# Edge counting by half partitions in a graph network: spans of 20 targets, and work moved between VectorE and ScalarE

### Which function is being tuned?

```python
def gat_conv(x, src, dst, W, a_src, a_dst, bias, H, C, n):
    h = (x @ W).reshape(n, H, C)
    s_src = (h * a_src).sum(-1)
    s_dst = (h * a_dst).sum(-1)
    e = jax.nn.leaky_relu(s_src[src] + s_dst[dst], NEG_SLOPE)
    ...
x_norm = layer_norm(x, norm_g, norm_b)
out1 = gat_conv(x_norm, src, dst, W1, a_src1, a_dst1, b1, H1, C1, N)   # 4 heads of 192
out2 = gat_conv(out1, src, dst, W2, a_src2, a_dst2, b2, H2, C2, N)     # 2 heads of 96
```

### Which lines change?

Each group's counts are made for the two halves of the partitions apart: each half has a window of 20 targets and a base of its own. TensorE multiplies 64 rows by 200 columns, twice per chunk, into two banks. VectorE loads two bases and adds twice. VectorE also makes the source row of the last chunk, ScalarE those of the other three. ScalarE normalises the rows, with `x_shift` = -mean x rstd, which VectorE now finds per tile in the first stage. W2 is loaded in the first stage.

```diff
+HALVES = 2
+ROWS = P // HALVES
-WIN = 40
+WIN = 20
 KEYS = T * WIN
...
+        def bank_pair(g):
+            return ps_c[:, g % 2 * HALVES:(g % 2 + 1) * HALVES, :]
...
                 sp.dma_start(wu[:, :, :], a["Wu"][0:D, :].rearrange("(k p) n -> p k n", p=P)).then_inc(wu_in, 16)
+                sp.dma_start(w2[:, :, :], a["W2"].rearrange("(k p) n -> p k n", p=P)).then_inc(keep["w2_in"], 16)
...
+                def normalise(t):
+                    act.wait_ge(scale_ready, t + 1)
+                    if t >= 2:
+                        act.wait_ge(turned, t - 1)
+                    nc.scalar.activation(x0[t % 2][:, :], acc[:, t, :], ACT.Identity, bias=x_shift[:, t:t + 1],
+                                         scale=rstd[:, t, 0:1]).then_inc(x0_ready, 1)
...
                 def sources(hot_s, g, signal, count):
-                    for c in range(CHUNK):
+                    for c in range(CHUNK - 1):
...
-                    every = hot_s[:, :, :].rearrange("p c n -> p (c n)")
+                    every = hot_s[:, 0:CHUNK - 1, :].rearrange("p c n -> p (c n)")
...
+                        if slot == 3 and t + 1 < T:
+                            normalise(t + 1)
...
-                def pair_products(b, out):
+                def pair_products(b, out, halves):
+                    n = P // halves
                     for c in range(CHUNK):
-                        last = nc.tensor.matmul(out[:, 0:KEYS], hot_src[b][:, c, :], hot_key[b][:, c, :],
-                                                start=(c == 0), stop=(c == CHUNK - 1))
+                        for half in range(halves):
+                            rows = slice(half * n, (half + 1) * n)
+                            last = nc.tensor.matmul(out[:, half, 0:KEYS], hot_src[b][rows, c, :],
+                                                    hot_key[b][rows, c, :], start=(c == 0),
+                                                    stop=(c == CHUNK - 1))
...
-                        if g >= RING:
-                            pe.wait_ge(pairs_added, g - RING + 1)
-                        pair_products(g % RING, ps_c[:, g % RING, :]).then_inc(pairs_ready, 1)
+                        if g >= 2:
+                            pe.wait_ge(pairs_added, HALVES * (g - 1))
+                        pair_products(g % RING, bank_pair(g), HALVES).then_inc(pairs_ready, 1)
...
-                def key_columns(hot_k, g):
+                def key_columns(hot_s, hot_k, g):
+                    nc.vector.tensor_scalar(hot_s[:, CHUNK - 1, :], column_ids[:, 0:P],
+                                            src_r[:, ds(g * CHUNK + (CHUNK - 1), 1)], None, ALU.is_equal)
                     for c in range(CHUNK):
                         last = nc.vector.tensor_scalar(hot_k[:, c, :], column_ids[:, :],
                                                        keys[:, ds(g * CHUNK + c, 1)], None, ALU.is_equal)
...
-                def normalise(t):
+                def find_scale(t):
                     dve.wait_ge(std_ready, t + 1)
                     nc.vector.reciprocal(rstd[:, t, :], std[:, :]).then_inc(dve_step, 1)
                     dve.wait_ge(dve_step, step.up())
                     nc.vector.tensor_tensor(again[:, t:t + 1], std[:, 0:1], rstd[:, t, 1:2], ALU.mult)
-                    if t >= 2:
-                        dve.wait_ge(turned, t - 1)
-                    nc.vector.tensor_scalar(x0[t % 2][:, :], acc[:, t, :], mean_var[:, t, 0:1], rstd[:, t, 0:1],
-                                            ALU.subtract, ALU.mult).then_inc(x0_ready, 1)
+                    nc.vector.scalar_tensor_tensor(out=x_shift[:, t:t + 1], in0=mean_var[:, t, 0:1], scalar=-1.0,
+                                                   in1=rstd[:, t, 0:1], op0=ALU.mult, op1=ALU.mult)\
+                        .then_inc(scale_ready, 1)
...
-                        if more and slot == 2:
-                            normalise(t + 1)
+                        if more and slot == 1:
+                            find_scale(t + 1)
...
-                        base = dve.value_load(base_i[0:1, ds(g, 1)], min_val=0, max_val=NP - WIN)
+                        base = [dve.value_load(base_i[0:1, ds(half * LISTED + g, 1)], min_val=0, max_val=NP - WIN)
+                                for half in range(HALVES)]
                         dve.wait_ge(pairs_ready, g + 1)
-                        if g >= 1:
-                            dve.wait_ge(pairs_added, g)
-                        add_pairs(base, ps_c[:, g % RING, :]).then_inc(pairs_added, 1)
+                        for half in range(HALVES):
+                            if g + half >= 1:
+                                dve.wait_ge(pairs_added, HALVES * g + half)
+                            add_pairs(base[half], bank_pair(g), half).then_inc(pairs_added, 1)
...
@@ graph_attention
-                sp.dma_start(w2[:, :, :], a["W2"].rearrange("(k p) n -> p k n", p=P)).then_inc(w2_in, 16)
...
-                act.wait_ge(shift_found, 1)
...
-                nc.vector.scalar_tensor_tensor(out=x_shift[:, :], in0=x_mean[:, :, 0], scalar=-1.0, in1=x_rstd[:, :, 0],
-                                               op0=ALU.mult, op1=ALU.mult).then_inc(shift_found, 1)
```

More of the change, by code:

```diff
@@ L123, in edges_and_projection @@
         group_hi = sb("group_hi", [P, LISTED])
[L124 to L127, removed]
+        lo = sb("lo", [LISTED, HALVES])
+        hi = sb("hi", [LISTED, HALVES])
+        too_wide = sb("too_wide", [LISTED, HALVES])
+        BASES = HALVES * LISTED
+        bases = sb("bases", [LISTED, BASES + 1])
+        base_i = sb("base_i", [1, BASES + 1], I32)
         RING = 4
@@ L143, in edges_and_projection @@
         std = sb("std", [P, 2])
+        x_shift, w2 = keep["x_shift"], keep["w2"]
         again = sb("again", [P, T])
@@ L182, in edges_and_projection @@
         x0_ready = sem("x0_ready")
+        scale_ready = sem("scale_ready")
         b_spread = sem("b_spread")
@@ L298, in _ @@
                 roots(0)
+                normalise(0)
                 take_turned(x0_t[0], 1)
@@ L311, in _ @@
                 act.wait_ge(pairs_ready, GROUPS)
-                wide = act.value_load(base_i[0:1, LISTED:LISTED + 1], min_val=0, max_val=LISTED)
+                wide = act.value_load(base_i[0:1, BASES:BASES + 1], min_val=0, max_val=BASES)
                 with act.If(wide > 0):
@@ L328, in _ @@
                 nc.tensor.transpose(ps_c[0:LISTED, 0, P:2 * P], group_hi[:, :], ident[:, :]).then_inc(range_turned, 1)
-                pe.wait_ge(base_found, 2)
-                nc.tensor.matmul(ps_c[:, 1, 0:LISTED + 1], ones[0:LISTED, :], bases[:, :], start=True,
+                pe.wait_ge(base_found, HALVES + 1)
+                nc.tensor.matmul(ps_c[:, 1, 0:BASES + 1], ones[0:LISTED, :], bases[:, :], start=True,
                                  stop=True).then_inc(base_spread, 1)
-                def pair_products(b, out):
+                def pair_products(b, out, halves):
+                    n = P // halves
                     for c in range(CHUNK):
-                        last = nc.tensor.matmul(out[:, 0:KEYS], hot_src[b][:, c, :], hot_key[b][:, c, :],
-                                                start=(c == 0), stop=(c == CHUNK - 1))
+                        for half in range(halves):
[3 more added lines that the diff above has]
+                                                    stop=(c == CHUNK - 1))
                     return last
@@ L387, in _ @@
                             turn(t + 1)
-                wide = pe.value_load(base_i[0:1, LISTED:LISTED + 1], min_val=0, max_val=LISTED)
+                wide = pe.value_load(base_i[0:1, BASES:BASES + 1], min_val=0, max_val=BASES)
                 with pe.If(wide > 0):
@@ L394, in _ @@
                             pe.wait_ge(gen_src, w * GROUPS + g + 1)
-                            pair_products(0, ps_c[:, 0, :]).then_inc(gen_pairs, 1)
+                            pair_products(0, bank_pair(0), 1).then_inc(gen_pairs, 1)
             @block.vector
@@ L413, in _ @@
                 dve.wait_ge(range_turned, 1)
-                nc.vector.tensor_reduce(lo[:, :], ps_c[0:LISTED, 0, 0:P], AX_X, ALU.min).then_inc(dve_step, 1)
-                nc.vector.tensor_reduce(hi[:, :], ps_c[0:LISTED, 0, P:2 * P], AX_X, ALU.max).then_inc(dve_step, 1)
+                turned_ends = ps_c[0:LISTED, 0, 0:2 * P].rearrange("g (e s p) -> g e s p", e=2, s=HALVES)
+                nc.vector.tensor_reduce(lo[:, :], turned_ends[:, 0, :, :], AX_X, ALU.min).then_inc(dve_step, 1)
+                nc.vector.tensor_reduce(hi[:, :], turned_ends[:, 1, :, :], AX_X, ALU.max).then_inc(dve_step, 1)
                 dve.wait_ge(dve_step, step.up(3))
@@ L419, in _ @@
                 nc.vector.tensor_tensor(hi[:, :], hi[:, :], lo[:, :], ALU.subtract).then_inc(dve_step, 1)
-                nc.vector.tensor_scalar(bases[:, 0:LISTED], ident[0:LISTED, 0:LISTED], lo[:, 0:1], None,
-                                        ALU.mult).then_inc(base_found, 1)
```

(53 more changed lines are left out.)

### What does the profiler show before the change?

One profiled execution on the slowest core, in us unless ns is written; L12 is line 12 of the kernel. 1 busy time (PEld: TensorE's weight loads), 2 busy tenths in 40 slices (PEclk: granted clock), 3 DMA queues, 4 the chain that ended last, 5 costly groups with the idle time before them and its releaser, 6 DMA issues.

```text
span 1481.7 us, 24287 instructions
## 1 busy us (share of the span) xinstructions
PE 1272.8 (86%) x7020; PEld 1125.1 (76%) x7021; DVE 895.7 (60%) x1791; ACT 502.6 (34%) x1008; POOL 565.1 (38%) x474
## 2 busy tenths in 40 slices
PE   5867777869999779899999994689799999999992
PEld 3433344459999568579999994688799999999992
DVE  5887897967885987357784553234254544444443
ACT  5777871147774176232111110011111111111110
POOL 4000000000000000670007765988888880663872
PEclk9999998989999989799999997789899999999996
DMA  5577300101100020585239967667666762563799
GB/s 201 191 293 294 146 1 22 39 34 36 38 1 1 1 71 17 176 304 181 107 117 392 369 206 252 200 200 238 219 211 218 223 217 95 189 194 126 193 245 317
DMA packets 102694, 243.49 MB, mean 164 GB/s; under 512 B 11681, under 2 KB 45355, under 8 KB 101868
## 3 DMA queue, kind: packets, MB, share of 16 engines
q1 hardware_dynamic: 67532, 137.78, 27.6%
q10 hardware_dynamic: 26784, 73.36, 13.9%
q0 software_dynamic: 8320, 31.63, 7.5%
HBM read 156.53 MB, written 86.19 MB: 164 GB/s over the span
## 4 chain that ended last, share of the span: by engine, by line
PE 44%; POOL 6%; DMA 5%; issue 3%; DVE 1%; POOLq 0%; ACTq 0%; DVEq 0%; SPq 0%; ACT 0%
PE banks L1579 24%; PE banks L1598 12%; POOL w_lo L1449 4%; DMA raw<-in_gWu 3%; PE banks L1566 3%; PE banks L1533 2%; POOL w_hi L1433 1%; PE banks L1587 1%; PE banks L1551 1%; DMA raw<-in_gWd 1%; DMA w_hi<-y_dram,place_i 1%; DMA y_dram<-y 0%; PE banks L1542 0%; POOL w_hi L1497 0%; DVE x_lo L1840 0%
## 5 line engine op out<-in xcount | busy, mean ns | idle before, releaser
L1449 POOL TENSOR_TENSOR w_lo<-raw,w_hi 128x768 fp32r<-128x768 f32 x162 | 302.9, 1870 | 175.4 <-PE banks L1579 88.0
L1579 PE MATMUL banks<-w_hi,x_hi 128*128 (+1 forms) x828 | 298.4, 360 | 49.1 <-POOL w_lo L1449 41.4
L1703 ACT CAST x_hi<-banks 128x384 fp32r<-128x384 f32 x140 | 67.2, 480 | 655.3 <-issue 208.2
L1579 PE MATMUL banks<-w_lo,x_hi 128*128 (+1 forms) x828 | 285.4, 345 | 0.0
L1579 PE MATMUL banks<-w_hi,x_lo 128*128 (+1 forms) x828 | 284.7, 344 | 0.0
L865 PE MATMUL banks_a<-h,weights 128*128 128x194 f32 (+1 forms) x1200 | 185.2, 316 | 26.9 <-DVE weights L1009 26.3
L865 PEld LDWEIGHTS banks_a<-h,weights 128*128 128x128 f32 x1200 | 182.7, 195 | 33.1 <-DVE weights L1009 28.4
L1579 PEld LDWEIGHTS banks<-w_hi,x_hi 128*128 128x128 f32 x828 | 160.6, 194 | 51.3 <-issue 49.8
L1579 PEld LDWEIGHTS banks<-w_lo,x_hi 128*128 128x128 f32 x828 | 161.1, 195 | 0.0
L1579 PEld LDWEIGHTS banks<-w_hi,x_lo 128*128 128x128 f32 x828 | 160.5, 194 | 0.1
L1433 POOL TENSOR_SCALAR w_hi<-raw 128x768 fp32r<-128x768 f32 x162 | 144.0, 889 | 3.7 <-DMA raw<-in_sWu 3.6
(11 more groups left out here) (256 smaller groups left out, 2047.5 us busy)
## 6 DMA issues: line engine op xcount, KB each, us to landing
list_dram<-h SPq DMA_DIRECT2D x5, 4656.0 KB, 13.9
x_row<-list_dram ACTq DMA_DIRECT2D x52, 388.0 KB, 3.8
raw<-in_gWg SPq DMA_DIRECT2D x96, 192.0 KB, 2.7
raw<-in_gWu SPq DMA_DIRECT2D x96, 192.0 KB, 3.3
raw<-in_gWd SPq DMA_DIRECT2D x48, 384.0 KB, 3.2
y_dram<-y ACTq DMA_DIRECT2D x48, 384.0 KB, 3.5
y_dram<-h SPq DMA_DIRECT2D x5, 1536.0 KB, 17.2
shift_rows<-shift_dram SPq DMA_DIRECT2D x6, 1280.0 KB, 5.8
```

The lines of the kernel that those rows point to most:

```text
L1449: nc.gpsimd.tensor_tensor(w_lo[:, b, q * D:(q + 1) * D], r, hi.bitcast(F32), ALU.subtract).then_inc(piece_cut, 1)
L1579: last = nc.tensor.matmul(ps[:, 0:I], rows[b][:, k, :], piece(buffer, w, k, which * I, I), start=(k == 0 and m == 0), stop=(k == KD - 1 an ...
L1703: nc.scalar.copy(x_hi[b][:, 3 * part:3 * part + 3, :], ps_x[:, 0:I]).then_inc(x_hi_ready, 1)
```

### How fast was the old version?

| | |
|---|---|
| time, median of 3 | 1485.05 us (1480.93 to 1487.87) |
| profiled execution | 1483.44 us, span 1481.7 us |
| first stage | from 0 to about 222 us of the span |
| VectorE busy, 120 to 160 us and 160 to 200 us | 33.08 and 35.02 us of 40 |
| ScalarE busy, the same stretches | 31.07 and 33.41 us of 40 |
| TensorE busy, the same stretches | 28.48 and 30.79 us of 40 |
| share of the DMA engines in use, the same | 0.77 and 0.04 |
| tile of rows from one `bn_stats` to the next | 20.82 us (from 127.24 us), 18.44 us (from 168.87 us to 187.31 us) |

### What did the forecast say?

The prediction took VectorE to set the pace in the first stage, with a second base load per group as the remaining cost: 1485 + 40 (loads) - 5 (normalisation) - 5 (earlier next stage) = 1515 us, range 1468 to 1548.

### Faster or slower?

Run time went up by 3.9%.

The kernel after takes 1539.84 us (median of 4 runs, 1538.70 to 1543.26) against 1484.44 us before: a ratio of 1.0386, 95% interval 1.0351 to 1.0420. It is slower by about 55 us. The profiled execution took 1539.19 us with a span of 1537.4 us.

What follows compares the result with a forecast made beforehand.

Steps and rivals of the forecast that it cites:

- One load is the gap between the dot products and the add: First stage, VectorE: the add starts 0.83 us later in a quiet tile, 1.51 us at transfer share 0.77; read as one load's latency.
- The share of 0.77: First stage: transfer share of the busy tile where the add after the dot products starts 1.51 us later.
- Two loads in series: First stage, VectorE: two loads plus the wait between adds make a plain group 2.1 us quiet, up to 3.3 us busy.
- 40 us in all: First stage: cost of the second load per group, taken as 40 us instead of over 60 us if it held everywhere.
- the hoped-for overlap: First stage, VectorE: loads may partly overlap, one of two reasons for taking 40 us rather than over 60 us.
- Counting per half nearly cancels on VectorE: First stage, plain group: two adds about 0.67 us for 0.48 net, comparisons 0.83 us for 1.01.
- The normalisation moved away gives 5 us: First stage, VectorE: moving row normalisation away frees about 0.5 us a tile, 5 us over ten tiles.
- The next stage gains 5 us by the early W2 and `x_shift`: Next stage: TensorE waited 10.0 us for W2, ScalarE 8.9 us for x_shift; much hidden behind VectorE, so 5 us counted.
- The other side: Loads overlap, TensorE runs both 64-row halves at once, earlier start counts fully: about 1472 us; faster by over 0.5% given 0.32.
- the two gains of 5 us: 5 us from normalisation moved off VectorE in the first stage, 5 us from the next stage starting earlier.

### Why was the forecast right in kind and short in size?

The kernel became slower by 3.9% because VectorE now reads two window bases into registers per group, and these loads come one after the other. Three numbers show it. With the second half's bases written into the program as literals, one load left and everything else kept, the time fell from 1539.84 to 1487.97 us. With no load it fell to 1458.85 us, 1.5% under the kernel before. And a second, useless load alone made the kernel before slower by 2.6%, 36.5 us. The second load of the kernel after is thus worth about 50 us: 52 us by the medians, 48 us when each is set against the kernel before of its own session (1484.44 and 1480.95 us). Up to about 9 us of it, an estimate, may belong to the register address of the second add (a pair of adds takes 0.87 us, and 0.76 us where the second address is a literal).

The prediction was 1515 us in a range of 1468 to 1548 us. Its mechanism was right and its size short: it added 30 us where 55 us were measured. At 0.54 for slower, and with a range that reached below the kernel before, it was not a confident forecast. Point by point:

- *One load is the gap between the dot products and the add, 0.83 us in quiet tiles and 1.5 us under transfers.* This held. Without loads the add starts 0.03 us behind the dot products. With a second, useless load in the kernel before the gaps were 1.46 and 3.19 us. The lengthening is the transfers' doing: with the zero-filling transfers held back until the counting was done, tiles of the kernel after that had taken 28.26 us took 23.65 us. The share of 0.77 that the prediction names is the mean of 40 us; in the 1.51 us gap itself the share was 1.02.
- *Two loads in series, 2.1 us a plain group in quiet tiles, up to 3.3 us in busy ones.* The timeline after shows 2.14 us where no transfers run (147.45 to 149.59 us) and, under full transfers, 3.23 us from one pair of adds to the next (139.88 to 143.11 us).
- *40 us in all, since longer tiles dilute the transfers and loads may partly overlap.* This term was too small: the second load measured about 50 us. The transfers did fill a smaller share of each tile (0.59 for 0.78), but tiles without them grew as well, from 18.44 to 23.64 us, and nothing shows the hoped-for overlap: in the gaps the second load added 0.63 us without transfers and 1.3 to 1.7 us with them, about what one load costs.
- *Counting per half nearly cancels on VectorE.* Roughly so, but on the costly side: a plain group needs 1.56 us of VectorE without loads (it was 1.41 us). I had taken 0.83 us for the comparisons; they take about 0.89 us, since halving the columns saved only 47 ns of 315. The Trainium skill, "VectorE: DVE Perf Modes", "Side-by-side", gives about 150 cycles of start-up per instruction and four 16-bit elements a cycle; an estimate from that is 52 ns saved per comparison, and the 47 ns measured agree. For the two adds I had taken 0.67 us net; they take 0.68 us with literal addresses and 0.79 us as built. With one load left the halves cost about 4 us more than the same kernel with whole partitions (1487.97 and 1483.91 us).
- *The normalisation moved away gives 5 us.* Not seen in the total: with the halves undone and all else kept the ratio to the kernel before was 1.0010 (0.9988 to 1.0032). VectorE got the source rows of the last chunk in exchange, 19.3 us busy.
- *The next stage gains 5 us by the early W2 and `x_shift`.* The rest of the program after the first stage was 5.5 us shorter, and 5.4 and 4.1 us shorter in the two versions with literals. But with the halves undone, where W2 and `x_shift` are as early, it was only 0.9 us shorter, and 2.4 us in the kernel before with nothing but a second load. A gain of a few us is not ruled out and not shown.
- *The other side: loads overlap, TensorE runs the halves at once.* The second part happens, at least in part, and pays nothing. At the full granted clock eight half products of 200 columns take 0.52 us where four full ones of 400 took 0.85 us, but VectorE sets the pace, and TensorE waits 74.3 us for its adds.

So of the 25 us by which the forecast was short, about 10 us lie in the size of the second load, about 4 us in the halves, and the rest in the two gains of 5 us, which did not show in the total.

Why was one load already so dear? It is in VectorE's own order, so the add behind it does not start until it returns. Before, a plain group's 1.41 us of queued work covered one load; only the gaps after a wait on VectorE's own results showed. A second load used up the cover, though not equally. Without transfers it lengthened a plain group of the kernel before only from 1.41 to 1.59 us, while plain groups of the kernel after take 2.14 us, for 1.56 us without loads. A likely reason is the wait between the two adds: the next loads stand behind the second add, which itself waits for the first. No run takes that wait away alone, so how much of the step from about 36 to about 50 us is due to it is not shown.

### What carries over to other kernels?

A value read into a register at run time was, on VectorE here, a wait in the engine's own order that its busy time does not show; count the loads per group, add up their latency as measured next to a wait that nothing covers, and compare it with the work that is queued between the place where the loads can start and the instruction that needs them. Splitting a tile to halve the columns doubles what is paid per piece (a load, an add's fixed time, a wait), and here the columns saved were cheap. Where the profile gives "issue" as the releaser and the program has a register load at that place, try literals or fewer loads before moving arithmetic between engines.

### What did the runs show of the hardware?

- A register load on VectorE took about 0.6 to 0.8 us without transfers and 1.3 to 1.7 us while transfers filled the DMA engines (share 1.01 to 1.03, about 400 GB/s). This is read from the idle time before an add behind the dot products: 0.03 us with no load; 0.83 us with one and 1.46 us with two without transfers; 1.51 and 3.19 us beside them. Behind `x_shift` it was 0.58 and 1.21 us, and 1.25 and 2.57 us. Two in a row thus took about twice the time of one. The Trainium skill, "Runtime: NRT & Kernel Launch", "Instruction fetch mechanics", says that loads into sequencer registers are round trips and cost about 200 ns a register. It says so of the loads in the program's preamble, which no run here times; the loads inside this kernel took at least three times that figure.
- Without register loads the tiles of the first stage took 17.36 us beside 366 GB/s of transfers and 17.37 us beside 2 GB/s: the transfers slowed nothing else on that path.
- A pair of adds whose second window starts at a register's value took 0.87 us, and 0.76 us where that start is a literal, about 0.1 us less. The second load goes with the register in these runs, so the address as the cause is likely and not isolated.
- TensorE's granted clock did not set the length of these tiles: one at 0.86 was as long as one at 0.93 (23.65 and 23.64 us), and without loads one at 0.89 as long as one at 1.00 (17.37 us).
